# VectorE makes all low parts of the split tables, one product and one sum per tile, and another order of the last transposes

### What does this kernel compute?

```python
e = jnp.stack([tbl_0[ids[:, 0]], ..., tbl_31[ids[:, 31]]], axis=1)      # (2048, 32, 16) f32
z = jnp.sum(e[:, row, :] * e[:, col, :], axis=2)                         # all 496 pairs i < j
h = jnp.concatenate([z, dense_ctx], axis=1)                              # (2048, 512)
h = jnp.maximum(h @ W_top1 + b_top1, 0.0)                                # 512 x 512
h = jnp.maximum(h @ W_top2 + b_top2, 0.0)                                # 512 x 256
y = h @ W_top3                                                           # 256 x 1
```

### What was edited?

All ten units' low parts are made by VectorE as (rest - middle); TensorE's products with the identity and its negative, which made those of the first four units, ScalarE's copies of them and the matrix `minus` are gone. ScalarE makes all ten blocks of half 1's hot rows of the largest kind (VectorE made four of them). A tile's products are one instruction (and the small one for distance 16 as before), its sums one. VectorE makes half 0's hot rows one unit later. The identity is loaded later, with the weights. For the last tile the four transposed quarters lie side by side in one PSUM bank, each waiting until the one before is copied, and quarters 0 and 1 are transposed and copied ahead of the last steps of the seventh turn's layers.

```diff
-        end_zT_ps = [emb_ps[:, 0, 0:P], mlp_ps[:, 0, 0:P], mlp_ps[:, 1, 0:P], emb_ps[:, 1, 0:P]]
+        end_zT_ps = [emb_ps[:, 0, q * P:(q + 1) * P] for q in range(QUARTERS)]
...
-                    pool.wait_ge(multiplied, PIECES * (tile - SLOTS + 1))
+                    pool.wait_ge(multiplied, tile - SLOTS + 1)
...
             for u in range(len(units)):
-                late = u and units[u][0] != units[u - 1][0]
-                if not late:
-                    high(u)
-                if 2 <= u < PE_UNITS + 2:
-                    low(u - 2)
-                if u:
-                    middle(u - 1)
-                if late:
-
-                    high(u)
-            middle(len(units) - 1)
-
-
-            ONE = [i for i, (step, n, at) in enumerate(STEPS) if n == LAST and (
-                at if step == "distance" else at.start) >= EARLY_BLOCKS]
-            for i in ONE[0:2]:
-                hot_steps(1, i, i + 1)
+                high(u)
+                middle(u)
+
+
+            ONE = sum(n == LAST for _, n, _ in STEPS)
+            hot_steps(1, 0, 3)
             spread(0)
-            for i in ONE[2:]:
-                hot_steps(1, i, i + 1)
+            hot_steps(1, 3, 9)
             spread(1)
+            hot_steps(1, 9, ONE)
...
                 if t == LAST_TILE:
                     for m in range(K2):
                         first_relu(t // 2, m)
-                    layers_end(t // 2)
+                    copy_end_sums(0)
+                    for m in range(K3):
+                        second_relu(t // 2, m)
+                    copy_end_sums(1)
+                    copy_y(t // 2)
...
-            for q in range(QUARTERS):
+            for q in range(2, QUARTERS):
                 copy_end_sums(q)
...
                 for u in range(len(units)):
                     rest(u)
-                    if u > PE_UNITS:
+                    if u:
                         low(u - 1)
-                    if u == KINDS:
+                    if u == KINDS + 1:
                         first_one_hots(0, range(LAST))
-                    if u == KINDS + 2:
+                    if u == KINDS + 3:
                         first_one_hots(0, [LAST])
...
-                    dve.wait_ge(reduced, PIECES * tile)
-                for piece in range(PIECES):
-                    multiply(tile, PIECE[piece], 2 * piece)
+                    dve.wait_ge(reduced, tile)
+                multiply(tile, sum(QUARTER, []), 0)
                 if tile < LAST_TILE:
                     select(tile + 1)
...
-                for piece in range(PIECES):
-                    dve.wait_ge(multiplied, PIECES * tile + piece + 1)
-                    reduce(tile, 2 * piece, 2)
+                dve.wait_ge(multiplied, tile + 1)
+                reduce(tile, 0, QUARTERS)
...
             split_tables()
-            first_one_hots(1, [LAST], EARLY_BLOCKS)
             select(0)
...
-            def left(u):
-
-                pe.wait_ge(high_made, u + 1)
-                pe.wait_ge(middle_made, u + 1)
-                n = units[u][1]
-                rows = kinds[n].rows
-                for b in range(2):
-                    last = nc.tensor.matmul(split_ps(u)[:, b, :], ident[0:rows, 0:rows],
-                                            unit_of(raw[n], u)[:, b, :], start=True, stop=False)
-                    for part in range(2):
-                        last = nc.tensor.matmul(split_ps(u)[:, b, :], minus[0:rows, 0:rows], part_of(u, part)[:, b, :],
-                                                start=False, stop=(part == 1))
-                last.then_inc(left_made, 1)
...
-                    if q == 2:
-
-                        pe.wait_ge(y_copied, len(TURNS) - 1)
+
+                    pe.wait_ge(end_copied, q)
...
             end_transpose(0)
             second_layer(len(TURNS) - 2, LAST_TILE)
+            end_transpose(1)
             output(len(TURNS) - 2)
             end_first_layer(0)
-            for q in range(1, QUARTERS):
+            end_first_layer(1)
+            for q in range(2, QUARTERS):
                 end_transpose(q)
                 end_first_layer(q)
```

More of the change, by code:

```diff
@@ L10 @@
 SUM_SLOTS = 2
-PIECES = 2
 QUARTERS = 4
-PE_UNITS = 4
-EARLY_BLOCKS = 4
 ROUND = float(3 * 2 ** 22)
@@ L52, in dlrm_tower @@
     IOTA = consts.shape[1] - max(k.inner for k in kinds)
-    WEIGHTS = 5
+    WEIGHTS = 6
     assert K1 == QUARTERS and K2 == 4 and K3 == 2 and PAIRS + ND == K1 * P and F * QUARTERS == P
@@ L61, in dlrm_tower @@
     QUARTER = [list(range(4 * q + 1, min(4 * q + 5, F // 2))) for q in range(QUARTERS)]
-    PIECE = [QUARTER[0] + QUARTER[1], QUARTER[2] + QUARTER[3]]
     STEPS = []
@@ L106, in dlrm_tower @@
         const = sb("const", [P, consts.shape[1]])
-        minus = sb("minus", [P, P], BF16)
         z_flat = z[0:HALVES * LOOKED, :, :].rearrange("p s n -> p (s n)")
@@ L158, in dlrm_tower @@
         middle_made = sem("middle_made")
-        left_made = sem("left_made")
-        low_copied = sem("low_copied")
         low_made = sem("low_made")
-        ident_loaded = sem("ident_loaded")
-        minus_made = sem("minus_made")
         blocks_found = sem("blocks_found")
@@ L216, in upper @@
             return held.bitcast(BF16)[:, :, 1::2]
-        def low_of(u):
-            return (low_copied, u + 1) if u < PE_UNITS else (low_made, u + 1 - PE_UNITS)
         def part_of(u, part):
@@ L249, in _ @@
             sp.dma_start(const[:, :], consts).then_inc(const_loaded, 16)
-            sp.dma_start(ident[:, :], identity).then_inc(ident_loaded, 16)
             sp.dma_start(ids_all[:, :, :], ids.rearrange("(t p) f -> p t f", p=P)).then_inc(ids_loaded, 16)
@@ L264, in _ @@
             sp.wait_ge(low_made, KINDS - 1)
-            for tensor, source in ((b1_sb[:, :], b1), (b2_sb[:, :], b2), (w3_sb[:, :], w3),
+            for tensor, source in ((ident[:, :], identity), (b1_sb[:, :], b1), (b2_sb[:, :], b2), (w3_sb[:, :], w3),
                                    (w1_sb[:, :, :], w1.rearrange("(c p) n -> p c n", p=P)),
@@ L306, in one_hot @@
                 k = kinds[n]
-                act.wait_ge(dist_made[n], (k.outer * (half - 1) - EARLY_BLOCKS if n == LAST else k.outer * (half - 2))
-                            + lot.stop)
+                act.wait_ge(dist_made[n], k.outer * (half - (1 if n == LAST else 2)) + lot.stop)
                 blocks = hot[n][0:k.rows, half % 2, lot, :]
@@ L326, in spread @@
                 if tile >= 2:
-                    act.wait_ge(multiplied, PIECES * (tile - 1))
+                    act.wait_ge(multiplied, tile - 1)
                 nc.scalar.copy(emb_ps[:, tile % 2, :], emb[:, s, 0:F * D]).then_inc(emb_ready, 1)
@@ L377, in middle @@
                 nc.scalar.copy(part_of(u, 1), upper(split_ps(u))).then_inc(middle_made, 1)
-            def low(u):
-                act.wait_ge(left_made, u + 1)
-                nc.scalar.copy(part_of(u, 2), split_ps(u)).then_inc(low_copied, 1)
             act.wait_ge(numbers_made, 1)
@@ L482, in rest @@
                 if u >= 2:
-                    dve.wait_ge(middle_made, u - 1)
-                    dve.wait_ge(*low_of(u - 2))
+                    dve.wait_ge(low_made, u - 1)
                 held = unit_of(raw[units[u][1]], u)
@@ L495, in split_tables, with first_one_hots @@
                     rest(u)
-                    if u > PE_UNITS:
+                    if u:
                         low(u - 1)
-                    if u == KINDS:
+                    if u == KINDS + 1:
                         first_one_hots(0, range(LAST))
-                    if u == KINDS + 2:
+                    if u == KINDS + 3:
                         first_one_hots(0, [LAST])
                 low(len(units) - 1)
-            def first_one_hots(half, some, most=P):
+            def first_one_hots(half, some):
                 dve.wait_ge(wide_loaded[half], 16)
@@ L507, in first_one_hots @@
                     k = kinds[n]
-                    for a in range(min(k.outer, most)):
+                    for a in range(k.outer):
                         nc.vector.tensor_scalar(hot_of(n, half, a), wide_of(n, half),
@@ L533, in add @@
                     if tile >= SLOTS:
-                        dve.wait_ge(multiplied, PIECES * (tile - SLOTS + 1))
+                        dve.wait_ge(multiplied, tile - SLOTS + 1)
                     dve.wait_ge(masked[n], tile + 1)
@@ L619, in last_pairs @@
             def last_pairs():
-                tile, before = LAST_TILE, PIECES * LAST_TILE
+                tile = before = LAST_TILE
                 dve.wait_ge(emb_ready, 2 * (tile + 1))
@@ L636, in _ @@
             number_blocks()
-            dve.wait_ge(ident_loaded, 16)
-            nc.vector.tensor_scalar(minus[:, :], ident[:, :], -1.0, None, ALU.mult).then_inc(minus_made, 1)
             dve.wait_ge(ids_loaded, 16)
@@ L676, in look_up_kind @@
                                         if m == n and c < (f + 1) * k.outer * width)
```

(10 more changed lines are left out.)

### What did one profiled run look like?

How to read it: one execution, slowest core, us unless ns; L and a number is a source line. 1 busy time by engine, 2 the same in 40 slices (tenths; PEclk the granted TensorE clock), 3 DMA queues, 4 the chain that set the end, 5 groups by cost and what they waited for, 6 DMA issues and landing times.

```text
span 381.9 us, 8468 instructions
## 1 busy us (share of the span) xinstructions
PE 307.7 (81%) x3599; PEld 285.1 (75%) x3599; DVE 353.9 (93%) x233; ACT 261.1 (68%) x283; POOL 263.0 (69%) x276
## 2 busy tenths in 40 slices
PE   0664996658399959996899779994999499989786
PEld 0334996658398949895899679894989499977685
DVE  4248999999999999999999999999999999999992
ACT  2444676989678989598969986998879811212221
POOL 5777877777777777777777777777777777773000
PEclk9997898969699988999699969997899979999899
DMA  7962803101311013010311030011110100110000
GB/s 179 276 174 76 273 11 112 8 8 9 109 10 8 8 20 101 6 12 7 113 9 9 7 112 8 10 8 7 9 9 8 8 8 9 10 9 4 0 2 2
DMA packets 17519, 16.89 MB, mean 44 GB/s; under 512 B 9964, under 2 KB 15196, under 8 KB 17482
## 3 DMA queue, kind: packets, MB, share of 16 engines
q1 hardware_dynamic: 8499, 14.04, 12.0%
q0 software_dynamic: 8704, 2.25, 7.6%
q10 hardware_dynamic: 279, 0.07, 0.1%
HBM read 16.27 MB, written 0.07 MB: 43 GB/s over the span
## 4 chain that ended last, share of the span: by engine, by line
DVE 67%; issue 20%; PE 8%; ACT 2%; DMA 1%; SPq 0%; DVEq 0%
DVE z L574 33%; DVE prod L561 17%; DVE emb L536 6%; DVE picked L525 4%; DVE hot L509 2%; DVE parts L491 1%; PE mlp_ps L759 1%; DVE prod L566 1%; PE mlp_ps L660 1%; PE emb_ps L660 1%; PE emb_ps L703 1%; ACT parts L381 1%; DMA ids_all<-ids 1%; ACT parts L377 1%; DVE mlp_ps L487 1%
## 5 line engine op out<-in xcount | busy, mean ns | idle before, releaser
L291 POOL DMA_INDIRECT emb<-table,ids_all x255 | 245.4, 962 | 77.8 <-issue 77.4
L681 PE MATMUL late_ps<-parts,hot 125*128 125x160 bf16 x1920 | 141.1, 237 | 4.8 <-DVE hot L509 4.8
L681 PEld LDWEIGHTS late_ps<-parts,hot 125*128 125x128 bf16 x1920 | 138.5, 100 | 5.1 <-DVE hot L509 4.9
L574 DVE TENSOR_REDUCE z<-prod 128x256 f32<-128x4096 f32 (+3 forms) x33 | 133.5, 4087 | 0.0
L561 DVE TENSOR_TENSOR prod<-emb_ps,emb 128x4096 f32<-128x4096 f32 (+3 forms) x33 | 129.6, 3966 | 1.5
L302 ACT ACTIVATE hot<-wide,const 125x1024 bf16<-125x1024 f16 (+2 forms) x90 | 107.3, 1229 | 0.0
L311 ACT ACTIVATE hot<-hot,const 125x2048 bf16<-125x2048 bf16 (+2 forms) x57 | 99.9, 1774 | 0.1
L681 PE MATMUL rows_ps<-parts,hot 125*128 125x64 bf16 (+1 forms) x1056 | 50.4, 224 | 32.3 <-DVE picked L525 32.2
L681 PEld LDWEIGHTS rows_ps<-parts,hot 125*128 125x128 bf16 x1056 | 48.3, 116 | 35.3 <-issue 35.2
L759 PE MATMUL mlp_ps<-zT,w_sb 128*128 128x256 f32 (+1 forms) x256 | 55.2, 376 | 1.4 <-ACT zT L338 1.4
L759 PEld LDWEIGHTS mlp_ps<-zT,w_sb 128*128 128x128 f32 x256 | 47.2, 198 | 7.3 <-ACT zT L338 1.8
(11 more groups left out here) (64 smaller groups left out, 142.2 us busy)
## 6 DMA issues: line engine op xcount, KB each, us to landing
wide<-numbers_dram SPq DMA_DIRECT2D x8, 960.0 KB
emb<-table,ids_all POOLq DMA_INDIRECT x255
prod<-tables SPq DMA_DIRECT2D x4, 700.0 KB
w_sb<-w SPq DMA_DIRECT2D x1, 1024.0 KB, 5.5
w_sb<-w SPq DMA_DIRECT2D x1, 512.0 KB, 6.5
w_sb<-tables SPq DMA_DIRECT2D x1, 350.0 KB
h<-tables SPq DMA_DIRECT2D x1, 336.0 KB
prod<-tables SPq DMA_DIRECT2D x4, 81.2 KB
```

The source lines that it names most:

```text
L291: nc.gpsimd.indirect_dma_start(emb[:, s, f * D:(f + 1) * D], None, gathered_tables[f - LOOKED], bass.IndirectOffsetOnAxis(ap=at, axis=0)). ...
L574: nc.vector.reduce_sum(z[:, s, first:end], prod_flat[:, first * D:end * D].rearrange("p (q d) -> p q d", d=D), AX_X).then_inc(reduced, 1)
L681: last = nc.tensor.matmul(rows_of(n, f), hot[n][0:k.rows, half % 2, a, f * HALF + i * P:f * HALF + (i + 1) * P], parts[n][0:k.rows, part, ...
```

### How fast was the old version?

| | before |
|---|---|
| time, median of 3 | 383.03 us |
| profiled execution: its time, its span | 383.68 us, 381.9 us |
| PE (TensorE matmul) busy | 307.7 us (81%) |
| DVE (VectorE) busy | 353.9 us (93%) |
| ACT (ScalarE) busy | 261.1 us (68%) |
| POOL (GpSimd) busy | 263.0 us (69%) |
| chain that ended last, by engine | DVE 67%, issue 20%, PE 8%, ACT 2% |
| DVE idle before L487 (tables), its releaser ACT L381 or L377 | 14.1 us |

### What did the forecast say?

VectorE could be 9 us early, but GpSimd's gathers would become the bound, so only 5.8 us count; with 1.3 us from the tail, 383.0 - 5.8 - 1.3 = 375.9 us, range 373.5 to 379.7.

### Did it help?

Faster: a run takes 0.88% less time than it did.

The changed kernel takes 379.77 us (median of 20, 377.44 to 383.05); the kernel before takes 383.56 us (median of 20). The ratio leaves out four executions of the kernel before that were in a slower state (388.3 to 388.6 us); it is 0.9912, with a 95% interval of 0.9883 to 0.994: about 3.4 us faster (2.3 to 4.5), less than half of the 7.1 us that were forecast, and just outside the range (up to 379.7) on the slow side. A gain within 1% had been given a chance of 0.11. The profiled execution, at 377.9 us (span 376.1 us), is one of the quickest of the 20; the one of before, at 383.68 us, is a usual one. So the two traces show 5.8 us of difference where the times show 3.4.

A forecast was written before the change was run, and what follows sets the result against it.

The forecast's parts named there:

- GpSimd becomes the bound: At tile 15, GpSimd's last gather holds the last product to 351.4 us, so 5.8 of VectorE's 9 us count.
- 2 us of landing: At the last tile: estimated time for tile 15's last gather, issued until 348.2 us, to land before 1 us of copies.
- Start, 7 us forecast: In the table splitting: waits behind ScalarE's copies go, so the first product starts near 44.5 instead of 51.54 us.
- near 37: In the table splitting: the last low part comes near 37 us instead of 44.5, at about 2 us a unit.
- ScalarE's slack should absorb: At tile 2: ScalarE's extra 8.5 us of hot rows delays the look-up to about 65 us, absorbed by its slack.
- Merges, about 2 us: In the steady tiles: a merge saves 0.05 to 0.07 us; two merges in 15 tiles give about 2 us.
- Tail, 1.3 us: After VectorE's last sum: with two quarters transposed earlier, the lag before its transpose nearly goes, saving 1.3 us.
- The strongest way to the other side: At tiles 2 to 4: ScalarE delivers both halves late, VectorE stalls some 10 us, giving 387 us; slower had chance 0.05.

### Why was the prediction right on the direction and wrong on the size?

The forecast was 375.9 us, 7.1 us under 383.0. Measured were 379.77 us; by the ratio of 0.9912 to the kernel before that is about 3.4 us less.

**Main cause of the measured gain.** VectorE no longer waits for ScalarE's copies of low parts, which started the first product 4.9 us earlier in the trace; a tile costs it 0.127 us less; and the last transposes follow its sums more closely. With only the low parts moved to VectorE the kernel took 379.94 us beside 383.39 (3.5 less), with only the merges and the new tail 380.17 beside 383.11 (2.9 less).

**The step that failed: "GpSimd becomes the bound", so that 5.8 of 9 us count.** The forecast had VectorE 9 us early and held it back at the last tile by GpSimd's last gather, to 351.4 us. In the trace the last tile's first product stood at 352.68, 4.6 us earlier than before, and not because of a gather: with one gather less in 13 tiles, so that GpSimd was done 15 us earlier, the kernel took 379.7 us, the same. VectorE itself was late, as the next two paragraphs tell. The forecast's 2 us of landing were a guess that no trace shows; in the changed kernel the last gather of the tile ahead landed 1.3 us after its issue, which puts the last tile's at about 349.3 us. (The forecast's own terms, 348.2 + 2 + 1, give 351.2 and not 351.4.)

**Start, 7 us forecast: too high, 4.9 in the trace.** That VectorE's waits for ScalarE's copies of low parts would go was right: a wait of 5.13 us at 16.12 us and its like are gone, and the first product starts at 46.68 instead of 51.54 us. Two terms were missed. The last low part came at 38.3 instead of "near 37", as VectorE now waits 4.4 us for the tables' loads. And the look-up of tile 0 didn't follow at once: at half clock after an idle stretch its 120 matmuls took 11.20 us instead of 8.47, and VectorE waited 2.63 us for them. The start varies: 44.81 to 48.60 us over seven kernels with all low parts on VectorE, 49.87 to 53.69 over three without.

**"ScalarE's slack should absorb" the extra hot rows: wrong.** The average share of ScalarE hid that its work stands in a fixed order: it stood 5.15 us from 53.4 us on, waiting to spread tile 1, with hot rows still to make. They were ready at 68.5 us, TensorE had waited 10.5 us for them, its look-up then took 9.80 us at a lowered clock instead of 8.47, and VectorE waited 2.05 us at tile 2. With the spread of tile 1 put behind the hot rows, or with four blocks of them made by VectorE again, that wait is gone. In the times the move of the four blocks of hot rows costs 3.4 us where only the low parts are changed besides (383.39 against 379.94 us) and nothing in the changed kernel (379.77 against 379.68). Why it costs so much in the one and nothing in the other stays open: in the traces of the first pair the last tile's product started within 0.3 us of each other (354.48 and 354.80), and the difference lay in the tail (26.0 and 24.0 us).

**What else was lost, and what is not shown.** The two parts, low parts on the one side and merges and tail on the other, don't add up: 3.5 and 2.9 us alone, but 3.7 together (379.68 beside 383.44, the four blocks made by VectorE). The forecast had nothing for the end of the kernel beyond the gather. The traces show two losses there, where TensorE's clock fell. First, ScalarE spreads the last tile only after the second layer's Relus and `copy_y` of the turn before. In the changed kernel's trace the spread was done at 352.64 us, just in time for VectorE, done at 352.54; where the clock fell in that turn, its first layer took 8.86 instead of 7.17 us, and VectorE waited 1.3 to 1.5 us: in four of ten profiled executions (one of each kernel). Second, the new tail took 23.3 to 23.4 us in four kernels, but 24.4, 24.8 and 26.0 in three others, whose clock fell in other places. With the last spread ahead of those layers and one gather less a tile, a kernel with both parts and VectorE's four blocks took 376.79 us beside 383.39, 6.6 less, which is the whole sum of the two parts. That speaks for the place of the spread as a limit, but doesn't prove it: the kernel was executed four times, it has two edits, and the 2.9 us that it gains are more than the 1.5 us of the wait. Nor is the spread a fixed ceiling: at full clock it began 19.0 to 19.3 us after the tile ahead had its first product, at the lower clock 20.7, early start or not. These losses may also be why the changed kernel's usual time lies 1.9 us above that of its trace; no slower execution of the changed kernel itself was profiled.

**Merges, about 2 us: right.** A tile went from 20.383 to 20.256 us, 1.8 us in 14 periods. The Trainium skill, in "VectorE: DVE Perf Modes", section "The TRN2 errata — SBUF-src ops pay a fixed extra latency per instruction", says that one large tile pays that latency once and many small ones each pay it. The trace agrees in direction; here merging two saves 0.06 us, and the next instruction starts some 0.08 us before the one ahead of it has ended.

**Tail, 1.3 us: right at the clock of the trace.** The last transpose came 0.2 us after VectorE's last sum instead of 1.5, and from the last tile's first product to the end it took 23.4 instead of 24.6 us, in the changed kernel and in the kernel with the new tail alone (381.25 us beside 383.44). But the tail varies more than that between executions, as said above.

**The strongest way to the other side**, stalls of some 10 us at tiles 2 to 4, named the right mechanism with a size that was far too great: one stall, of 2.05 us.

### What carries over to other kernels?

When an early stage is shortened, follow the gain to the last instruction: for each engine that serves the last tile, list everything that its queue holds ahead of that service. The gather that seemed to be the limit wasn't it; a copy that merely stood behind another turn's layers came within 0.1 us of holding VectorE up, and did so by 1.3 to 1.5 us in other traces. An engine with a low busy share has no slack for work that its fixed order puts behind a wait, and a chain that ends "just in time" in one trace costs in the executions where TensorE's clock falls inside it. And gains of two changes that were measured one by one need not add up: time them together.

### What did the runs show of the hardware?

- TensorE's granted clock fell to half for stretches of several microseconds (0.50 from 32 to 36 us in the changed kernel), in other places in other kernels' traces: 32 f32 matmuls of 256 columns took 7.17 or 8.86 us, the last turn's of 128 columns between 3.84 and 6.76 us. It fell in idle stretches of 4.77 and 10.52 us (0.80 and 0.50 there), but also with TensorE 3.33 us busy of 4 (granted 0.81). Whether VectorE's timing decides which layers are hit, or chance, the traces don't tell.
- Two f32 products of 4096 and 3584 elements took 8.22 us, one of 7680 took 8.16: the 0.15 us that a single instruction takes beyond its elements (256 took 0.415 us and 4096 took 4.424, so an element 1.044 ns and the rest 0.148 us) is partly hidden: the next instruction starts 0.08 us before the end of the one ahead.
- The tables' loads vary from execution to execution: VectorE's longest wait for one was 2.3 us in the changed kernel and 5.4 us in one that differs from it only by the place of two copies after 58 us.
